# Two key blocks per step, and one wide exponential, in the last query chunk of an attention stage

## The chip, the cores and the metric

The kernel runs on one core of one Trainium2 chip. The metric is the device time of that core in microseconds (us), from launch to end, as the median of several runs; a profiled execution gives in addition a trace, whose span runs from the first to the last instruction.

## The reference, cut to what matters

A graph layer (with GRU cells) is added to `x` of 3327 rows of 128, and then a transformer layer: causal attention with 4 heads of 32 and 2 key/value heads, and a mixture of 8 experts with the best two taken. The change is in the attention alone. There is one batch, so the 3327 rows are one sequence.

```python
scores = jnp.einsum('bhtd,bhsd->bhts', q, k) / jnp.sqrt(jnp.float32(HD))
scores = jnp.where(causal[None, None], scores, jnp.float32(-1e+30))
att = jax.nn.softmax(scores, axis=-1)
y = jnp.einsum('bhts,bhsd->bhtd', att, v).transpose(0, 2, 1, 3).reshape(Bx, Tx, Cx)
x = x + y @ wo.T
```

## The kernel before

The rows are padded to 26 blocks of 128. The stages follow one another in programs of their own: graph layer, GRU, projection to queries and keys, `attention_program`, `experts_program`. Each program writes out one instruction list per engine by hand, with semaphores between them, and a program begins when every engine has finished the one before.

Attention goes by chunks of queries (`QCH`): six chunks of 4 blocks (512 queries) and a last chunk, number 6, of 2 blocks (256 queries, blocks 24 and 25). Within a chunk it goes by steps, listed by `attention_plan`: first the diagonal blocks, then one step for every earlier key block. Chunk 6 has 2 diagonal steps and 24 others; all chunks together have 110.

In a step `n` the scores lie transposed, keys on the partitions and queries along the row, in the PSUM tile `S` of four banks of 512 floats, one bank for each head. `scores(n)` on TensorE (L1508) waits until the exponential of step n-1 has read `S` (`s_e`, L1512). It then issues, for each head, the product of a key block with the queries (L1515), in float32 with a contraction of 32, each head in its own 32 rows of the array. In the trace each such float32 product is two passes, so four heads are eight matmuls. A bf16 product (L1521) with the constant `two` adds the negated row maxima `NR`; diagonal steps add a causal mask (L1526). ScalarE takes one exponential over all four heads (L1576), from `S` to one of two buffers `pt`. While it runs, TensorE does `values(n-1)` (L1539, into `O`) and `sums(n-1)` (L1546, into `D`), each of eight passes with the four heads in four column groups of the array. The order on TensorE is thus scores(n), values(n-1), sums(n-1), scores(n+1).

The row maxima of chunk c+1 are worked out during the steps of chunk c (tasks "max" and "row", L1468 on TensorE, L1616 on VectorE). Chunk 6 has no such tasks, as no chunk follows: only the output projection of chunk 5 (task "proj", L1504 and L1640) in its second step. After the last step VectorE divides (L1651, L1653), the last projection follows, and the program ends. GpSimd meanwhile scatters rows for the first share of the experts to `xtable` (`scatter`, L1717); `experts_program` loads them from there (L1864) once all have landed.

Of the kernel before, what the change touches and what calls it, by code (L numbers as in the profile page):

```python
# [5 lines left out]
P = 128  # L6
# [27 lines left out]
AH, KV, HD = 4, 2, 32  # L34
# [1327 lines left out]
def attention_plan():  # L1362

    steps, tasks = [], []
    for c, (q0, nb) in enumerate(QCH):
        steps += [(c, q0 + i, i) for i in range(nb)] + [(c, kb, None) for kb in range(q0)]  # L1370
    tasks = [[[], [], []] for _ in steps]
    first = [next(n for n, s in enumerate(steps) if s[0] == c) for c in range(len(QCH))] + [len(steps)]
    for c in range(len(QCH) - 1):
        nb = QCH[c + 1][1]
        todo = [("max", c + 1, h, s, kc) for kc in range(c + 2) for h in range(AH) for s in range(nb)]
        slots = [(n, g) for n in range(first[c], first[c + 1] - 1) for g in range(3)]
        for k, task in enumerate(todo):
            n, g = slots[k * len(slots) // len(todo)]
            tasks[n][g].append(task)
        tasks[first[c + 1] - 1][1].append(("row", c + 1))  # L1380
        tasks[first[c + 1] + 1][2].append(("proj", c))
    opening = [("max", 0, h, s, 0) for h in range(AH) for s in range(QCH[0][1])] + [("row", 0)]
    for c in range(EARLY):
        tasks[first[EARLY] + 3 + c][2].append(("turn", c))
    tasks[first[EARLY] + 9][0].append(("logits", 0))
    tasks[first[EARLY] + 17][0].append(("rank", 0))
    closing = [("proj", len(QCH) - 1)]
    number = {}
    for task in opening + [x for groups in tasks for group in groups for x in group] + closing:
        number[task] = len(number)  # L1390
    return steps, first, tasks, opening, closing, number


def attention_program(nc, t, T, E):
# [9 lines left out]
    Q32, K32, QA, KA, V, XL = (T[k] for k in ("Q32", "K32", "QA", "KA", "V", "XL"))  # L1404
    REP = AH // KV
    steps, first, tasks, opening, closing, number = attention_plan()
    width = [nb * P for _, nb in QCH]

    with ExitStack() as ctx:
        sem = lambda name: ctx.enter_context(nc.semaphore("t_" + name))  # L1410
        tile = lambda name, shape, dt=F32: ctx.enter_context(nc.sbuf_tensor("t_" + name, shape, dt))
        S = ctx.enter_context(nc.psum_tensor("t_S", [P, AH, BANK], F32))
        O = ctx.enter_context(nc.psum_tensor("t_O", [P, BANK], F32))
        D = ctx.enter_context(nc.psum_tensor("t_D", [P, BANK], F32))
        M = ctx.enter_context(nc.psum_tensor("t_M", [P, 2, BANK], F32))
        pt = tile("pt", [P, 2, AH, BANK])
# [5 lines left out]
        NR, two = tile("NR", [P, 2, BANK], BF16), T["two"]  # L1422
# [31 lines left out]
        def _(pe):  # L1454
# [51 lines left out]
                m.then_inc(s_m, 1)  # L1506

            def scores(n):  # L1508
                c, kb, i = steps[n]
                q0, col, w = QCH[c][0] * P, 0 if i is None else i * P, width[c]  # L1510
                if n:
                    pe.wait_ge(s_e, n)  # L1512
                for h in range(AH):
                    r = slice(HD * h, HD * (h + 1))
                    pe.matmul(S[:, h, col:w], K32[r, kb * P:(kb + 1) * P], Q32[r, q0 + col:q0 + w],  # L1515
                              start=True, stop=False, tile_position=(HD * h, 0))
                if n == first[c]:
                    pe.wait_ge(s_mr, number["row", c] + 1)
                for h in range(AH):
                    r = slice(HD * h, HD * (h + 1))  # L1520
                    m = pe.matmul(S[:, h, col:w], two[r, :], NR[r, c % 2, col:w],  # L1521
                                  start=False, stop=i is None, tile_position=(HD * h, 0))
                if i is not None:
                    for h in range(AH):
                        for r in range(0, P, HD):
                            m = pe.matmul(S[r:r + HD, h, col:col + P], T["eyeb"][:, r:r + HD], T["cmaskT"][:],  # L1526
                                          start=False, stop=True, tile_position=(0, r))
                m.then_inc(s_s, 1)

            def values(n):  # L1530
                c, kb, i = steps[n]
                col, w = 0 if i is None else i * P, width[c]
                pe.wait_ge(s_e, n + 1)
                if c and n == first[c]:
                    pe.wait_ge(s_os, c)
                for h in range(AH):
                    r = slice(HD * h, HD * (h + 1))
                    g = HD * (h // REP)
                    pe.matmul(O[r, col:w], V[:, kb, g:g + HD], pt[:, n % 2, h, col:w],  # L1539
                              start=n == first[c], stop=False, skip_group_check=True, tile_position=(0, HD * h))  # L1540

            def sums(n):
                c, kb, i = steps[n]
                col, w = 0 if i is None else i * P, width[c]
                for h in range(AH):
                    m = pe.matmul(D[HD * h:HD * (h + 1), col:w], T["ones"][:, 0:HD], pt[:, n % 2, h, col:w],  # L1546
                                  start=n == first[c], stop=False, skip_group_check=True, tile_position=(0, HD * h))
                m.then_inc(s_pv, 1)

            for what in opening:  # L1550
# [1 line left out]
            for n in range(len(steps)):  # L1552
                scores(n)
                for what in tasks[n][0]:
                    task(what)
                if n:
                    values(n - 1)
                for what in tasks[n][1]:
                    task(what)
                if n:  # L1560
                    sums(n - 1)
                for what in tasks[n][2]:
                    task(what)
            values(len(steps) - 1)
            sums(len(steps) - 1)
            for what in closing:
                task(what)

        @block.scalar
        def _(a):  # L1570
            for n, (c, kb, i) in enumerate(steps):
                col, w = 0 if i is None else i * P, width[c]
                a.wait_ge(s_s, n + 1)
                if n >= 2:
                    a.wait_ge(s_pv, n - 1)
                a.activation(pt[:, n % 2, :, col:w], S[:, :, col:w], ACT.Exp,  # L1576
                             scale=float(HD) ** -0.5).then_inc(s_e, 1)
                b0, nb = SHARES[0]
                if n == first[EARLY] + 1:
                    a.wait_ge(s_sq, EARLY)  # L1580
                    a.activation(E["ms"][:, 0:nb], T["squares"][:, 0:nb], ACT.Sqrt, bias=T["eps"][:, 1:2],
                                 scale=1.0 / C).then_inc(E["s_rt"], 1)
                if n == first[EARLY] + 10:
                    a.wait_ge(E["s_ex"], 1)
                    a.activation(E["pr"][:, 0:nb, :], E["pr"][:, 0:nb, :], ACT.Exp).then_inc(E["s_exd"], 1)

        @block.vector
        def _(v):
# [59 lines left out]
            def divide(c):  # L1648
                w = width[c]
                v.wait_ge(s_pv, first[c + 1])  # L1650
                v.reciprocal(rec[:, 0:w], D[:, 0:w]).then_inc(s_rec, 1)  # L1651
                v.wait_ge(s_rec, c + 1)
                v.tensor_tensor(os_[:, 0:w], O[:, 0:w], rec[:, 0:w], ALU.mult).then_inc(s_os, 1)  # L1653
# [1 line left out]
            for what in opening:  # L1655
                task(what)
            first_half, second = choose(v, step, E, 0), place(v, step, E, 0)
            for n, (c, kb, i) in enumerate(steps):
                k = n - first[EARLY] - 2
                if k == 0:  # L1660
                    nb = SHARES[0][1]
                    v.wait_ge(E["s_in"], 64)
                    v.wait_ge(E["s_rt"], 1)
                    step(v.reciprocal(E["scale"][:, 0:nb], E["ms"][:, 0:nb]))
                if 0 <= k < EARLY:
                    b0, nb = QCH[k]
                    v.tensor_tensor(T["R"][:, b0:b0 + nb, :], XL[:, b0:b0 + nb, :],
                                    E["scale"][:, b0:b0 + nb].unsqueeze(2).to_broadcast([P, nb, C]),
                                    ALU.mult).then_inc(E["s_r"], 1)
                for g in range(3):  # L1670
                    if g == 2 and c and n == first[c]:
                        divide(c - 1)
                    for what in tasks[n][g]:
                        task(what)
                if n >= first[EARLY] + 17:
                    next(second, None)
                    next(second, None)
                elif n >= first[EARLY] + 9:
                    next(first_half, None)
# [599 lines left out]
```

## Time and profile before

| | us |
|---|---|
| median of 3 runs | 1633.92 (1633.31 to 1635.62) |
| the profiled execution, its time | 1634.63 |
| the profiled execution, its span | 1632.8 |
| first scores of chunk 6 to the start of its final division | 1368.48 to 1427.97 |
| TensorE busy, whole span | 1444.3 (88%) |
| ScalarE busy, whole span | 657.4 (40%) |

Times in the trace count from the start of the span. A busy share is an average over stages with different limits, so the stretch of chunk 6 has to be read by itself. The granted clock of TensorE is given as a share of 2.4 GHz: 1.00 is 2.4 GHz and 0.50 is 1.2 GHz.

### The profile page before, as it was taken

What the parts mean: (1) busy time and instruction counts of PE and PEld (TensorE: products, weight loads), DVE (VectorE), ACT (ScalarE), POOL (GpSimd) and SP (SyncE); (2) the same over time, 40 slices, a digit from 0 to 9 for tenths busy, and PEclk for the clock granted to TensorE, in tenths of its full rate; (3) what the DMA queues carried; (4) which work ended last, traced back from release to release, by engine and by line L of the source; (5) the groups of instructions that cost most, each with busy time, mean ns of one, the idle gap of its engine ahead of it and who ended that gap; (6) DMA issues with size and microseconds to landing.
All of it is one profiled execution on the core that took longest, in us unless ns stands there. A gap on an engine that the chain in (4) does not pass through costs nothing. (4 is left out here: it accounts for less than half of the span.)

```text
span 1632.8 us, 23250 instructions
## 1 busy us (share of the span) xinstructions
PE 1444.3 (88%) x9630; PEld 711.1 (44%) x9630; DVE 1070.2 (66%) x1487; ACT 657.4 (40%) x585; POOL 101.5 (6%) x109
## 2 busy tenths in 40 slices
PE   4898996879999999999895788898999999989992
PEld 4343346434444444444343343333333333467772
DVE  5555543688888888888277867778676665035654
ACT  3000000477767767767155211343434444533330
POOL 0000000000000000000000000000000003500256
PEclk9899997989999999999896859999999999989996
DMA  4576740242232232220101234000000002111233
GB/s 161 182 248 190 242 137 1 84 149 107 84 110 99 84 118 91 84 84 0 44 0 54 77 90 155 2 2 2 2 1 2 2 1 62 41 52 52 71 84 102
DMA packets 58586, 128.67 MB, mean 79 GB/s; under 512 B 6853, under 2 KB 43757, under 8 KB 54765
## 3 DMA queue, kind: packets, MB, share of 16 engines
q1 hardware_dynamic: 55149, 120.31, 22.3%
q0 software_dynamic: 3328, 6.82, 1.4%
q8 instruction: 79, 1.29, 0.3%
q14 instruction: 30, 0.25, 0.0%
HBM read 109.52 MB, written 13.76 MB: 76 GB/s over the span
## 5 line engine op out<-in xcount | busy, mean ns | idle before, releaser
L646 PE MATMUL m_G<-room,m_hw 128*128 128x512 f32 (+1 forms) x1092 | 442.5, 565 | 6.4 <-DVE room L588 6.4
L646 PEld LDWEIGHTS m_G<-room,m_hw 128*128 128x128 f32 x1092 | 208.5, 191 | 242.4 <-issue 225.7
L1616 DVE TENSOR_REDUCE t_pm<-t_M 128x1 f32<-128x512 f32 (+3 forms) x392 | 232.6, 631 | 108.2 <-PE t_M L1468 71.8
L1576 ACT ACTIVATE t_pt<-t_S 128x2048 f32<-128x2048 f32 (+1 forms) x110 | 168.5, 1532 | 298.3 <-PE t_S L1521 182.4
L313 PE MATMUL a_ps<-a_at,H 128*128 128x512 f32 (+1 forms) x364 | 165.8, 598 | 10.8 <-DVE a_mm L263 10.8
L1468 PE MATMUL t_M<-KA,QA 96*32 96x512 bf16 (+3 forms) x1568 | 140.9, 383 | 33.2 <-DVE t_pm L1616 27.3
L588 DVE TENSOR_TENSOR room<-room 128x3328 f32<-128x3328 f32 x42 | 150.8, 3619 | 6.9 <-ACT room L616 4.2
L582 DVE TENSOR_SCALAR room<-NM,Ecol 128x3328 f32<-128x3328 f32 x52 | 101.6, 1953 | 65.9 <-PE m_G L646 64.1
L1468 PEld LDWEIGHTS t_M<-KA,QA 96*32 96x32 bf16 x1568 | 39.7, 97 | 171.5 <-DVE t_pm L1616 146.5
L1515 PE MATMUL t_S<-Q,K 32*128 32x512 f32 (+3 forms) x880 | 109.3, 567 | 3.0 <-ACT t_pt L1576 0.4
L313 PEld LDWEIGHTS a_ps<-a_at,H 128*128 128x128 f32 x364 | 67.9, 197 | 97.7 <-issue 80.6
L618 ACT ACTIVATE room<-room 128x3328 f32<-128x3328 f32 x26 | 77.4, 2977 | 80.6 <-DVE room L582 80.6
L1539 PE MATMUL t_O<-t_pt,V 128*32 128x512 f32 (+3 forms) x880 | 101.8, 539 | 6.2 <-DVE t_os L1653 6.1
L1546 PE MATMUL t_D<-t_pt,ones 128*32 128x512 f32 (+3 forms) x880 | 99.3, 527 | 0.0
L306 ACT COPY NS<-a_ps 128x1792 f32<-128x1792 f32 (+1 forms) x2 | 3.1, 1546 | 206.8 <-PEq L366 206.8
L621 ACT ACTIVATE room<-NM,EcolN 128x3328 f32<-128x3328 f32 x26 | 80.0, 3075 | 15.2 <-PE m_G L646 15.2
L616 ACT ACTIVATE room<-room 128x3328 f32<-128x3328 f32 x26 | 77.4, 2977 | 20.5 <-DVE room L582 20.5
L1717 POOL DMA_INDIRECT xtable<-R,x_slot x52 | 50.7, 975 | 543.1 <-DVE x_slot L1811 527.9
L260 DVE TENSOR_SCALAR room<-a_at 128x1792 fp8e4<-128x1792 f32 (+1 forms) x52 | 53.4, 1026 | 40.8 <-DMA a_at<-in_adjT 39.9
L624 ACT ACTIVATE room<-room 128x3328 f32<-128x3328 f32 x26 | 77.4, 2978 | 0.8
L1920 DVE TENSOR_TENSOR e_hh<-e_sg,e_ps 128x341 f32<-128x341 f32 x66 | 33.7, 510 | 61.0 <-ACT e_sg L1987 51.9
L1987 ACT ACTIVATE e_sg<-e_ps 128x341 f32<-128x341 f32 x66 | 30.1, 457 | 89.7 <-PE e_ps L2057 89.7
(289 smaller groups left out, 1758.8 us busy)
## 6 DMA issues: line engine op xcount, KB each, us to landing
a_at<-in_adjT SPq DMA_DIRECT2D x26, 896.0 KB, 4.8
room<-in_adjT SPq DMA_DIRECT2D x14, 1664.0 KB, 6.6
a_at<-in_adjT SPq DMA_DIRECT2D x26, 768.0 KB, 4.3
XR<-in_adjT SPq DMA_DIRECT2D x6, 1664.0 KB, 7.1
H<-in_adjT SPq DMA_DIRECT2D x6, 1664.0 KB, 7.0
e_xt<-xtable SPq DMA_DIRECT2D x15, 256.0 KB, 3.0
ytable<-e_y SPq DMA_DIRECT2D x15, 256.0 KB, 2.4
q_cs<-in_rope SPq DMA_DIRECT2D x1, 3328.0 KB, 11.0
```

Of the source, the lines that this page charges most:

```text
L313: m = pe.matmul(ps[:, a:a + w], H[:, b.row, :], at[:, b.slot, a:a + w], start=b.start, stop=False, skip_group_check=True)
L582: v.tensor_scalar(ys[n % NY], NM[:, h, :], Ecol[:, b * EROWS + h:b * EROWS + h + 1], 0.0, ALU.add, ALU.min).then_inc(s_z, 1)
L588: v.tensor_tensor(ys[n % NY], ys[n % NY], slots[b % NA], ALU.mult).then_inc(s_w, 1)
L616: a.activation(ys[n % NY], ys[n % NY], ACT.Exp).then_inc(s_y, 1)
L621: a.activation(ys[(n + 2) % NY], NM[:, 2, :], ACT.Relu, scale=-1.0, bias=EcolN[:, b * EROWS + 2:b * EROWS + 3]).then_inc(s_relu, 1)
L646: m = pe.matmul(G[:, k, 0:w], hw[:, b % 2, h * C:(h + 1) * C], ys[n % NY][:, c0:c0 + w], start=(n == 0), stop=(n == HEADS * NB - 1), skip_ ...
L1468: m = pe.matmul(bank[r:r + HD, 0:w], QA[0:STACK, h, q + r:q + r + HD], KA[0:STACK, h // REP, kc * BANK:kc * BANK + w], start=True, stop=no ...
L1515: pe.matmul(S[:, h, col:w], K32[r, kb * P:(kb + 1) * P], Q32[r, q0 + col:q0 + w], start=True, stop=False, tile_position=(HD * h, 0))
L1539: pe.matmul(O[r, col:w], V[:, kb, g:g + HD], pt[:, n % 2, h, col:w], start=n == first[c], stop=False, skip_group_check=True, tile_position ...
L1546: m = pe.matmul(D[HD * h:HD * (h + 1), col:w], T["ones"][:, 0:HD], pt[:, n % 2, h, col:w], start=n == first[c], stop=False, skip_group_che ...
L1576: a.activation(pt[:, n % 2, :, col:w], S[:, :, col:w], ACT.Exp, scale=float(HD) ** -0.5).then_inc(s_e, 1)
L1616: v.tensor_reduce(pm[:, kc, h, s:s + 1], bank[:, 0:w], AX, ALU.max).then_inc(s_mr, 1)
```

## The change

In a chunk of 2 blocks a step that is not diagonal takes two key blocks (`each = 4 // nb`), so chunk 6 has 2 + 12 steps and attention 98. The scores of the second block go to columns 256 to 511 of each head's bank, beside those of the first. Their first matmul does not set the start flag, as that of the first block has set it for the bank. The product with `NR` is one matmul per head of 512 columns, which reads the 256 columns twice through a broadcast. The exponential covers 128x2048 in place of 128x1024. `values` and `sums` run over both blocks. For the chunks of 4 blocks `each` is 1, and their instructions stay as they were.

```diff
-        steps += [(c, q0 + i, i) for i in range(nb)] + [(c, kb, None) for kb in range(q0)]
+        each = 4 // nb
+        steps += [(c, [q0 + i], i) for i in range(nb)] + [(c, [kb + j for j in range(each)], None)
+                                                          for kb in range(0, q0, each)]
...
             def scores(n):
-                c, kb, i = steps[n]
+                c, blocks, i = steps[n]
                 q0, col, w = QCH[c][0] * P, 0 if i is None else i * P, width[c]
+                count = len(blocks)
                 if n:
                     pe.wait_ge(s_e, n)
-                for h in range(AH):
-                    r = slice(HD * h, HD * (h + 1))
-                    pe.matmul(S[:, h, col:w], K32[r, kb * P:(kb + 1) * P], Q32[r, q0 + col:q0 + w],
-                              start=True, stop=False, tile_position=(HD * h, 0))
+                for j, kb in enumerate(blocks):
+                    for h in range(AH):
+                        r = slice(HD * h, HD * (h + 1))
+                        pe.matmul(S[:, h, j * w + col:(j + 1) * w], K32[r, kb * P:(kb + 1) * P],
+                                  Q32[r, q0 + col:q0 + w], start=j == 0, stop=False, skip_group_check=True,
+                                  tile_position=(HD * h, 0))
...
-                    m = pe.matmul(S[:, h, col:w], two[r, :], NR[r, c % 2, col:w],
-                                  start=False, stop=i is None, tile_position=(HD * h, 0))
+                    rows = NR[r, c % 2, col:w].unsqueeze(1).to_broadcast([HD, count, w - col])
+                    m = pe.matmul(S[:, h, col:col + count * (w - col)].rearrange("p (j q) -> p j q", j=count),
+                                  two[r, :], rows, start=False, stop=i is None, skip_group_check=True,
+                                  tile_position=(HD * h, 0))
...
             def values(n):
-                for h in range(AH):
+                for j, kb in enumerate(blocks):
+                    for h in range(AH):
...
-                    pe.matmul(O[r, col:w], V[:, kb, g:g + HD], pt[:, n % 2, h, col:w],
+                        pe.matmul(O[r, col:w], V[:, kb, g:g + HD], pt[:, n % 2, h, j * w + col:(j + 1) * w],
...
             def sums(n):
-                for h in range(AH):
-                    m = pe.matmul(D[HD * h:HD * (h + 1), col:w], T["ones"][:, 0:HD], pt[:, n % 2, h, col:w],
+                for j in range(len(blocks)):
+                    for h in range(AH):
+                        m = pe.matmul(D[HD * h:HD * (h + 1), col:w], T["ones"][:, 0:HD],
+                                      pt[:, n % 2, h, j * w + col:(j + 1) * w], start=n == first[c], stop=False,
...
         def _(a):
-            for n, (c, kb, i) in enumerate(steps):
-                col, w = 0 if i is None else i * P, width[c]
+            for n, (c, blocks, i) in enumerate(steps):
+                col, w = 0 if i is None else i * P, len(blocks) * width[c]
```

## Rows read from the trace of the kernel before

**Rows 1.** The page, part 1: busy us, share of the span, instructions.

```profile
PE 1444.3 (88%) x9630; PEld 711.1 (44%) x9630; DVE 1070.2 (66%) x1487; ACT 657.4 (40%) x585; POOL 101.5 (6%) x109
```

**Rows 2.** Timeline of the last two steps of chunk 6 (start us, us, engine, instruction).

```profile
1422.95 0.31 PEld L1515 LDWEIGHTS t_S<-Q,K 32*128 32x128 f32 x8 [0.60 <-ACT t_pt L1576]
...
1423.48 0.29 PE L1521 MATMUL t_S<-t_NR,two 32*128 32x256 bf16 x4
...
1423.70 0.64 PE L1539 MATMUL t_O<-t_pt,V 128*32 128x256 f32 x8
1423.81 1.02 ACT L1576 ACTIVATE t_pt<-t_S 128x1024 f32<-128x1024 f32 x1 [0.92 <-PE t_S L1521]
...
1424.16 0.61 PE L1546 MATMUL t_D<-t_pt,ones 128*32 128x256 f32 x8
1424.89 0.31 PEld L1515 LDWEIGHTS t_S<-Q,K 32*128 32x128 f32 x8 [0.60 <-ACT t_pt L1576]
...
1426.83 0.16 PEld L1539 LDWEIGHTS t_O<-t_pt,V 128*32 128x32 f32 x8 [0.60 <-ACT t_pt L1576]
```

**Rows 3.** Waits between 1382 and 1427 us: total us, times, longest.

```profile
ACT t_pt L1576 <- PE t_S L1521: 29.3, 24, 8.2
```

**Rows 4.** Timeline of 512-wide steps at the end of chunk 5 and after.

```profile
1364.98 0.31 PEld L1515 LDWEIGHTS t_S<-Q,K 32*128 32x128 f32 x8 [0.84 <-ACT t_pt L1576]
...
1365.95 0.39 PE L1521 MATMUL t_S<-t_NR,two 32*128 32x512 bf16 x4
...
1366.27 1.07 PE L1539 MATMUL t_O<-t_pt,V 128*32 128x512 f32 x8
1366.38 1.88 ACT L1576 ACTIVATE t_pt<-t_S 128x2048 f32<-128x2048 f32 x1 [1.52 <-PE t_S L1521]
...
1369.47 1.03 PE L1539 MATMUL t_O<-t_pt,V 128*32 128x512 f32 x8
...
1370.33 1.03 PE L1546 MATMUL t_D<-t_pt,ones 128*32 128x512 f32 x8
...
1371.29 0.31 PEld L1515 LDWEIGHTS t_S<-Q,K 32*128 32x128 f32 x8 [0.84 <-ACT t_pt L1576]
```

**Rows 5.** Groups of instructions, shapes apart, 1382 to 1426.8 us (busy us, mean ns).

```profile
L1515 PEld LDWEIGHTS t_S<-Q,K 32*128 32x128 f32 x184 | 7.2, 182 | 13.7 <-ACT t_pt L1576 13.7
```

**Rows 6.** Timeline of the first two steps after the diagonal in chunk 6.

```profile
1379.60 0.52 PEld L1515 LDWEIGHTS t_S<-Q,K 32*128 32x128 f32 x8 [0.22 <-issue]
...
1380.62 0.44 PE L1521 MATMUL t_S<-t_NR,two 32*128 32x256 bf16 x4
...
1381.10 1.02 ACT L1576 ACTIVATE t_pt<-t_S 128x1024 f32<-128x1024 f32 x1 [8.24 <-PE t_S L1521]
...
1384.12 0.71 PE L1515 MATMUL t_S<-Q,K 32*128 32x256 f32 x8
```

**Rows 7.** Stretches: us, busy us (x instructions) by engine, PEclk, DMA share, GB/s.

```profile
1380.00:1381.00 1.00, 1.00 (x15) 0.30 (x11) 0.97 (x6) 0.00 (x0) 0.70 (x2) 0.50 0.16 49
1381.00:1382.00 1.00, 0.99 (x20) 0.58 (x16) 0.37 (x4) 0.90 (x1) 0.99 (x1) 0.61 0.24 70
1405.00:1427.00 22.00, 20.59 (x320) 9.43 (x316) 0.00 (x0) 11.69 (x12) 9.61 (x10) 1.00 0.11 35
1440.00:1445.00 5.00, 4.83 (x17) 3.05 (x15) 1.49 (x3) 1.75 (x4) 0.00 (x0) 0.68 0.00 0
```

**Rows 8.** Timeline from the last sums to the first load and matmul of the experts.

```profile
1427.97 1.76 DVE L1651 RECIPROCAL t_rec<-t_D 128x256 f32<-128x256 f32 x1 [46.60 <-PE t_D L1546]
...
1432.54 4.57 SPq L1864 DMA_DIRECT2D e_xt<-xtable  x4
...
1435.63 1.09 PE L2028 MATMUL e_ps<-eye,e_xt 128*128 128x128 f32 x4 [4.61 <-DMA e_xt<-xtable]
```

**Rows 9.** Last scatter of the first share on GpSimd, and its line's DMAs to landing.

```profile
1416.44 0.96 POOL L1717 DMA_INDIRECT xtable<-R,x_slot  x1 [0.31 <-issue]
...
DMA to landing us min/median/max: 2.2/2.2/4.9
```

More of the change, by code:

```diff
@@ L1526, in scores @@
                             m = pe.matmul(S[r:r + HD, h, col:col + P], T["eyeb"][:, r:r + HD], T["cmaskT"][:],
-                                          start=False, stop=True, tile_position=(0, r))
+                                          start=False, stop=True, skip_group_check=True, tile_position=(0, r))
                 m.then_inc(s_s, 1)
             def values(n):
-                c, kb, i = steps[n]
+                c, blocks, i = steps[n]
                 col, w = 0 if i is None else i * P, width[c]
@@ L1535, in values @@
                     pe.wait_ge(s_os, c)
-                for h in range(AH):
-                    r = slice(HD * h, HD * (h + 1))
-                    g = HD * (h // REP)
-                    pe.matmul(O[r, col:w], V[:, kb, g:g + HD], pt[:, n % 2, h, col:w],
-                              start=n == first[c], stop=False, skip_group_check=True, tile_position=(0, HD * h))
+                for j, kb in enumerate(blocks):
+                    for h in range(AH):
+                        r = slice(HD * h, HD * (h + 1))
+                        g = HD * (h // REP)
+                        pe.matmul(O[r, col:w], V[:, kb, g:g + HD], pt[:, n % 2, h, j * w + col:(j + 1) * w],
+                                  start=n == first[c], stop=False, skip_group_check=True, tile_position=(0, HD * h))
             def sums(n):
-                c, kb, i = steps[n]
+                c, blocks, i = steps[n]
                 col, w = 0 if i is None else i * P, width[c]
-                for h in range(AH):
-                    m = pe.matmul(D[HD * h:HD * (h + 1), col:w], T["ones"][:, 0:HD], pt[:, n % 2, h, col:w],
-                                  start=n == first[c], stop=False, skip_group_check=True, tile_position=(0, HD * h))
+                for j in range(len(blocks)):
+                    for h in range(AH):
+                        m = pe.matmul(D[HD * h:HD * (h + 1), col:w], T["ones"][:, 0:HD],
+                                      pt[:, n % 2, h, j * w + col:(j + 1) * w], start=n == first[c], stop=False,
+                                      skip_group_check=True, tile_position=(0, HD * h))
                 m.then_inc(s_pv, 1)
@@ L1657, in _ @@
             first_half, second = choose(v, step, E, 0), place(v, step, E, 0)
-            for n, (c, kb, i) in enumerate(steps):
+            for n, (c, _, i) in enumerate(steps):
                 k = n - first[EARLY] - 2
```

## Prediction

> **What bounds the kernel now.** I read the page first. TensorE is busy for 88% of the span and ScalarE for 40% [rows 1], which suggests a kernel bound by TensorE. That is an average over all stages, so I went on to the stretch that the change touches, the 24 steps of chunk 6 after the diagonal.
>
> The timeline there shows the same step over and over [rows 2]. Scores begin at 1422.95, the product with `NR` at 1423.48, `values` at 1423.70, the exponential at 1423.81, `sums` at 1424.16, and the next scores at 1424.89. A step is 1.94 us. What ends the wait ahead of the next scores is the exponential: 1423.81 + 1.02 = 1424.83, and the scores start 0.06 us later. The exponential in turn starts 0.86 us after the scores of its own step do. So the loop that sets the pace is scores (0.86), exponential (1.02), semaphore (0.06), sum 1.94. `values` and `sums` of the step before lie beside the exponential and cost nothing. The waits tell the same: ScalarE waits for the scores in all 24 steps, 29.3 us in total [rows 3], and the weight loads of the scores wait 13.7 us for the exponential [rows 5]. There is one score tile, so the two engines take turns. Each turn has fixed parts: the first weight load, the way from TensorE to ScalarE, ScalarE's start, and the way back.
>
> **The change, part by part.**
>
> *The exponential.* Twelve of 128x2048 replace 24 of 128x1024. The first shape takes 1.88 us, in the 512-wide steps of chunk 5 [rows 4], the second 1.02 [rows 2]. Per pair of blocks that is 1.88 in place of 2.04, 0.16 less.
>
> *The scores.* For a pair, each of the four row groups takes four float32 passes of 256 columns and then one bf16 pass of 512. A 512-wide step has as many columns, in two passes of 512 and one bf16 pass. There the exponential starts 1366.38 - 1364.98 = 1.40 us after the scores [rows 4]. A 256-wide step has 0.53 us from scores to the `NR` product, a 512-wide one 0.97 [rows 4, 2], so 256 more columns per head cost 0.44 and the fixed part is 0.09. I take 1.40 for the pair as well, that is, the second block's key weights load under the passes of the first.
>
> Does a load hide there? The trace has no change from one key block to the next within a step, so I bound it. From below it costs nothing: the eight passes of a step already go in two rounds over the same four row groups, each with its own load, and the figures above (0.09 fixed, 0.44 per two rounds of 256 columns) leave no load of 0.18 us [rows 5] between them. From above, each of the two extra rounds waits one load of 0.18, which makes 1.40 + 0.36 = 1.76. I take the lower end, as the row groups and the kind of weights are the same as in the two rounds shown.
>
> The Trainium skill ("TensorE: Matmul & The Clock Gate", section "Part 3: Packing small matmuls") says that a weight load overlaps running matmuls only where its row group is another one. By that rule the second block's loads would wait, which is the upper end, a start of the exponential after 1.76 us and a gain near zero (a rival below). The two rounds of a step as the rows show them do not agree with it.
>
> *The loop of a pair.* 1.40 + 1.88 + 0.06 = 3.34 us, against 2 x 1.94 = 3.88. The saving is 0.54 per pair: 0.16 in ScalarE, 0.06 for one way back, and 0.32 in the scores (2 x 0.86 - 1.40).
>
> *`values` and `sums`.* They double per step and stay beside the exponential, if they fit. For 512-wide operands `values` takes 1370.33 - 1369.47 = 0.86 until `sums` starts, and `sums` 0.96 until the next scores; the scores take 0.97 and the `NR` product 0.32 until `values` [rows 4]. TensorE's own work per pair is therefore 0.97 + 0.32 + 0.86 + 0.96 = 3.11 us, under the 3.34 of the loop by 0.23. So the cover holds, but most of the slack is used. If every change of weights within a group cost the 0.09 of a group's start, `values` and `sums` with one more change each and the scores with one more, the work is 3.38; as the scores' share also delays the exponential, the loop is then 3.43.
>
> *Everything else.* The four `NR` matmuls per step become 12 x 4 in place of 24 x 4, of twice the columns, and lie within the 1.40. The broadcast read, the start flag and the buffers `pt` add no wait: the exponential of step n needs the sums of n-2, which come before the scores of n. No VectorE, GpSimd or DMA instruction moves. The tasks of chunk 5 keep their steps.
>
> *The sum, from 1379.60.* The first step after the diagonal runs at the low clock: 0.50 between 1380 and 1381, and it rises at about 1381.8 (0.61 over 1381 to 1382) [rows 7]. Its exponential starts 1381.10 - 1379.60 = 1.50 us after the scores [rows 6]. Two more rounds at half clock are 2 x 0.44 = 0.88, and the longer `NR` product some 0.11, as it straddles the rise. The first wide exponential thus starts at 1382.09, ends at 1383.97, and the next scores start at 1384.03. Before, two steps got to 1384.12 [rows 6], so the first pair gains 0.1 only. The other 22 steps take 1426.83 - 1384.12 = 42.71 [rows 2, 6]; eleven pairs take 11 x 3.34 = 36.74, a gain of 5.97. At the end the last exponential has two blocks' `values` and `sums` behind it that nothing covers: two more rounds each, 2 x 0.44 = 0.88 lost. Sum: 0.1 + 5.97 - 0.88 = 5.2 us less.
>
> *What comes after.* The division starts at 1427.97 and would start at 1422.8. The experts begin with a load at 1432.54 [rows 8] that needs the scatter on GpSimd. The last scatter starts at 1416.44 and lands 0.96 + 2.2 later, at 1419.6 [rows 9]. That leaves 12.9 us, so 5.2 can be passed on whole. One thing moves besides: the clock is low when the experts start, from their first matmul at 1435.63 [rows 8] until about 1443.2 (0.68 over 1440 to 1445) [rows 7], 7.6 us. If the time until the rise differs after the shift by 1.5 us either way, work at half clock changes by up to 0.75. I take zero and keep that for the range.
>
> Against the profiled execution's 1634.63 (span 1632.8 and 1.8 around it) this gives 1629.4. The profiled run is 0.7 above the median of the three runs, 1633.92; against the median it is 1628.7, which I give.
>
> **The rivals.**
>
> *TensorE becomes the bound or nearly so (chance 0.12).* The slack of 0.23 speaks for it. The loop is then 3.43: gain 42.71 - 11 x 3.43 = 4.98, less 0.09 in the first pair (0.1 becomes 0.0) and 0.88 + 0.18 at the end, 3.9 us; 1630.0. Still faster.
>
> *The second block's key weights don't load under the first's passes (chance 0.06).* The loop is 1.76 + 1.88 + 0.06 = 3.70: gain 42.71 - 40.70 = 2.0, the first pair loses 0.3, the end 0.88; 0.8 us, so 1633.1, no change. Against it stand the two rounds that already follow each other.
>
> *The gain is not passed on (chance 0.03).* Something with a fixed date holds the experts until 1432.5; then 1633.9. The scatter is the only candidate that I found, and it is 12.9 us early.
>
> *Slower: the four row groups lose their overlap for the second block (chance 0.03).* Its place is the second block's eight passes, if they, written without a start flag behind the first block's into the same banks, go one by one. A round of four costs 0.22, so eight alone cost 1.76 in place of 0.44, and the loop 3.34 + 1.32 = 4.66: 11 x 4.66 = 51.3, 8.6 lost, the first pair and the end make it 10.7, so 1644.6. With x more per pair the gain is 5.2 - 12x: none from 0.43, slower by 0.2% from 0.71. Against it: the second of today's two passes also goes on without a start into the same bank, and overlaps.
>
> **How the numbers follow.** The forecast, with its loop near 3.34, has 0.76. 0.2% of the time is 3.3 us, about what a measurement can tell from no change. The forecast and the first rival are both beyond it (0.88); I give faster 0.87, as a loop above 3.5 would fall short. Same is 0.10, slower 0.03. The range of the likeliest case is 1627.0 to 1630.5: the sum, 0.75 for the clock after it, and about 0.8 for the spread of the runs shown. To hold 8 in 10 I take the first rival in, up to 1631.2, and a little more below, 1626.6.
>
> **What would show it.** In the profile after: 12 exponentials of 128x2048 more and 24 of 128x1024 fewer, each wide one 1.88; scores to exponential 1.40; starts of the scores 3.34 apart; the weight loads of the scores still waiting for the exponential, not for TensorE; the division near 1422.8 and the experts' first load near 1427.3. Wrong would be a step of 3.6 or more, an exponential that starts more than 1.5 us after its scores, a last `sums` well over 0.9 later than the count above, or a low clock inside the pairs (it was 1.00 from 1405 to 1427 [rows 7]).

## The result, and the profile after

The changed kernel takes 1627.14 us (median of 6 runs, 1623.51 to 1628.61) against 1633.62 (6 runs, 1632.18 to 1635.62) for the kernel before. The ratio of the runs is 0.9956 with a 95% interval of 0.9943 to 0.9968, a gain of 7.2 us (5.2 to 9.3) where 5.2 was forecast. The median itself lies inside the range of the forecast; the ratio, applied to 1633.62, gives 1626.4, just under its low end, 1626.6. The profiled execution took 1628.61 (span 1626.8), 6.0 us less than that of before. So the direction and the mechanism came as forecast, and the size is what has to be explained.

The timeline of the changed kernel shows the first pair, two pairs of the regular part, the end of the chunk and the start of the experts (start us, us, engine, instruction).

```profile
1379.98 2.09 PE L1519 MATMUL t_S<-Q,K 32*128 32x256 f32 x16
...
1382.44 1.88 ACT L1586 ACTIVATE t_pt<-t_S 128x2048 f32<-128x2048 f32 x1 [9.20 <-PE t_S L1527]
...
1384.37 1.15 PE L1519 MATMUL t_S<-Q,K 32*128 32x256 f32 x16 [1.41 <-ACT t_pt L1586]
...
1411.03 0.74 PEld L1519 LDWEIGHTS t_S<-Q,K 32*128 32x128 f32 x16 [0.59 <-ACT t_pt L1586]
...
1412.32 1.07 PE L1547 MATMUL t_O<-t_pt,V 128*32 128x256 f32 x16
1412.43 1.88 ACT L1586 ACTIVATE t_pt<-t_S 128x2048 f32<-128x2048 f32 x1 [1.46 <-PE t_S L1527]
...
1413.21 1.05 PE L1555 MATMUL t_D<-t_pt,ones 128*32 128x256 f32 x16
...
1414.36 0.74 PEld L1519 LDWEIGHTS t_S<-Q,K 32*128 32x128 f32 x16 [0.59 <-ACT t_pt L1586]
...
1421.03 0.59 PEld L1547 LDWEIGHTS t_O<-t_pt,V 128*32 128x32 f32 x16 [0.59 <-ACT t_pt L1586]
...
1423.03 1.76 DVE L1661 RECIPROCAL t_rec<-t_D 128x256 f32<-128x256 f32 x1 [41.29 <-PE t_D L1555]
...
1427.60 4.36 SPq L1874 DMA_DIRECT2D e_xt<-xtable  x4
...
1430.49 1.09 PE L2038 MATMUL e_ps<-eye,e_xt 128*128 128x128 f32 x4 [4.41 <-DMA e_xt<-xtable]
...
1436.81 0.74 PE L2067 MATMUL e_ps<-partm,e_xT 128*128 x2
...
1439.20 0.93 PE L2087 MATMUL e_ps<-KA,e_hT 128*128 x6 [0.17 <-DVE e_hT L1937]
```

A regular pair is 1414.36 - 1411.03 = 3.33 us, against 1.94 for each single step [rows 2]. The exponential starts 1.40 after the scores, takes 1.88, and the next scores follow 0.05 behind it: they still wait for the exponential, not for TensorE. At the end, 2.00 us go from the last exponential to the division, where before it was 1427.97 - 1426.83 = 1.14 [rows 2, 8]. The division starts at 1423.03 and the experts' first load at 1427.60, where 1422.8 and 1427.3 were forecast. The waits of the changed kernel (total us, times, longest) say the same as those of before [rows 3]: ScalarE now waits 12 times for the scores, 4.1 us less in total.

```profile
ACT t_pt L1586 <- PE t_S L1527: 25.2, 12, 9.2
```

The stretches of the changed kernel answer to [rows 7] (us, busy us by engine, then TensorE's granted clock).

```profile
1381.00:1382.00 1.00, 1.00 (x16) 0.52 (x8) 0.75 (x8) 0.00 (x0) 0.70 (x2) 0.50 0.23 70
1382.00:1383.00 1.00, 0.96 (x24) 0.38 (x16) 0.00 (x0) 0.56 (x1) 0.69 (x2) 0.93 0.11 37
1385.00:1421.00 36.00, 34.85 (x568) 18.92 (x560) 0.00 (x0) 20.65 (x11) 24.89 (x26) 1.00 0.16 51
1435.00:1440.00 5.00, 4.83 (x23) 3.44 (x22) 1.93 (x4) 2.06 (x4) 0.00 (x0) 0.82 0.02 3
```

The clock is full in all regular pairs. It rises in the first pair only at about 1382.15, and after the restart of the experts at about 1436.8, 6.3 us after their first matmul at 1430.49. Before, the second time was 7.6 [rows 7, 8].

Where the 6.0 us of the profiled pair lie can be read off five dates:

| stretch | before | after | difference |
|---|---|---|---|
| start of the span to the division of chunk 5 (L1651 before, L1661 after) | 1371.51 | 1371.88 | +0.37 |
| from there to the last division | 56.46 | 51.15 | -5.31 |
| to the experts' first matmul (L2028, L2038) | 7.66 | 7.46 | -0.20 |
| to the first product of `hT` (L2077, L2087) | 9.36 | 8.71 | -0.65 |
| to the end of the span | 187.8 | 187.6 | -0.2 |

The second row is the change itself, and 5.31 is the forecast 5.2 to 0.1. The third and fourth, 0.85 together, lie behind it. For the fourth these rows of the kernel before stand against 1436.81 and 1439.20 above:

```profile
1442.00 1.34 PE L2057 MATMUL e_ps<-partm,e_xT 128*128 x2
...
1444.99 0.93 PE L2077 MATMUL e_ps<-KA,e_hT 128*128 x6 [0.17 <-DVE e_hT L1927]
```

The first of them is for the same two matmuls as at 1436.81, 6.37 us after the experts' first matmul before and 6.32 after. They took 1.34 us at the low clock and 0.74 at the full one, which is most of the 0.65.

### The profile page after: what moved, and what is told of

Same layout as the page of the kernel before. It is cut to its first block and busy times, and to the rows that moved or that the text cites. A ratio compares the mean times of both kernels' runs of the same rounds, so it can differ in the third digit from the quotient of the medians.

```text
span 1626.8 us, 23130 instructions
## 1 busy us (share of the span) xinstructions
PE 1438.8 (88%) x9582; PEld 712.2 (44%) x9582; DVE 1070.9 (66%) x1487; ACT 655.2 (40%) x573; POOL 101.1 (6%) x109
```

## The experiments

In what follows "reciprocal to reciprocal" is the second row of that table, "the restart" is the experts' first matmul, and "restart to `hT`" is the fourth row. Each run's ratio is to runs of the kernel before in the same measurement.

**The changed kernel once more.** No edit.

> The changed kernel once more, unaltered. In the profile so far attention is 5.3 us shorter and the rest 0.7 us. Theory A (the surplus over 5.3 us hangs on the date at which the experts start, by the time for which TensorE's clock stays low after its restart): in this profile the low stretch after the restart differs from 6.3 us only if the restart falls otherwise, and start of chunk 6 to final division is 54.2 us again; ratio 0.9955 to 0.9970. Theory B (something ahead of chunk 6 became faster): chunk 6 starts before 1368.5 us in this profile.

The ratio is 0.9972 (0.9961 to 0.9983), 4.6 us, less than the first time. Reciprocal to reciprocal is 1422.03 - 1370.86 = 51.17 us, the same as in the first profile. The restart to `hT` is 8.74, with 6.3 us at the low clock. The division of chunk 5 starts at 1370.86, 1.0 earlier than in the first profile, and chunk 6 at 1367.83, which was to be the sign of theory B. The second profile of the kernel before (below) has chunk 6 at 1366.90, so an early date does not belong to the change and tells nothing for B. Nothing that the change touches differs between the two profiles of the changed kernel, but the two measurements are 2.6 us apart.

**The wide exponential cut in two.**

```diff
-                a.activation(pt[:, n % 2, :, col:w], S[:, :, col:w], ACT.Exp,
-                             scale=float(HD) ** -0.5).then_inc(s_e, 1)
+                for j in range(len(blocks)):
+                    at = slice(j * width[c] + col, (j + 1) * width[c])
+                    m = a.activation(pt[:, n % 2, :, at], S[:, :, at], ACT.Exp, scale=float(HD) ** -0.5)
+                m.then_inc(s_e, 1)
```

> The changed kernel with the wide exponential cut in two of 128x1024, one for each key block, both after the scores of both blocks. It takes back one fixed part of an exponential per pair, 0.16 us by the two durations (2 x 1.02 - 1.88). Theory A (ScalarE sets the pace of a pair): loop 3.33 + 0.16 = 3.49 us, 1.9 us more than the changed kernel in all. Rival (TensorE's own 3.11 us per pair sets the pace): loop unchanged at 3.33.

Timeline of the kernel with two exponentials:

```profile
1405.98 0.74 PEld L1519 LDWEIGHTS t_S<-Q,K 32*128 32x128 f32 x16 [0.65 <-ACT t_pt L1588]
...
1407.39 1.94 ACT L1588 ACTIVATE t_pt<-t_S 128x1024 f32<-128x1024 f32 x2 [1.46 <-PE t_S L1527]
...
1409.38 0.74 PEld L1519 LDWEIGHTS t_S<-Q,K 32*128 32x128 f32 x16 [0.65 <-ACT t_pt L1588]
```

The loop is 3.40 in these rows and 3.39 on the mean, 0.06 longer and not 0.16: the two together take 1.94, as they overlap by 0.10. So ScalarE sets the pace, since its 0.06 is paid in full in every pair. Of a pair's gain of 0.55 only 0.06 is due to the one wide exponential. The rest comes with the scores of two blocks in one step: 0.32 in the scores (2 x 0.86 - 1.40), some 0.06 for one way back, and the 0.10 by which exponentials that follow each other directly overlap. Reciprocal to reciprocal is 51.89, and the ratio 0.9979 (0.9969 to 0.9989).

**The scores by head.**

```diff
-                for j, kb in enumerate(blocks):
-                    for h in range(AH):
+                for h in range(AH):
+                    for j, kb in enumerate(blocks):
```

> The changed kernel with the two loops of the scores swapped: for each head both key blocks, so that four passes in a row go to one row group. Theory A (the row groups overlap whatever the order in which passes are issued): 1.40 us from scores to exponential, no change of the time. Rival (a pass waits for the weights of its own row group and holds up those behind it): the second block's rounds lose their overlap, up to 1.3 us more per pair, 1.40 becomes 2.7 and the kernel is up to 16 us slower than the changed one.

Timeline of the kernel with the loops swapped:

```profile
1396.10 1.17 PE L1519 MATMUL t_S<-Q,K 32*128 32x256 f32 x16
1397.07 0.42 PE L1527 MATMUL t_S<-t_NR,two 32*128 32x512 bf16 x4
...
1397.52 1.88 ACT L1586 ACTIVATE t_pt<-t_S 128x2048 f32<-128x2048 f32 x1 [1.48 <-PE t_S L1527]
...
1399.45 1.17 PE L1519 MATMUL t_S<-Q,K 32*128 32x256 f32 x16
```

The exponential starts 1.42 after the scores, the loop is 3.35. Four passes in a row for one row group hold up the others by 0.02 us and no more, so the rival that the row groups lose their overlap has no place even in this order. The ratio is 0.9965 (0.9954 to 0.9977), not to be told from the changed kernel. In this profile reciprocal to reciprocal is 50.16, 1.0 less than in the changed kernel although its loop is longer. The low clock that sets in during the wait for the division of chunk 5 lasted 3.4 us in this execution, half of the 6.8 in the three profiles of the changed kernel.

**The last reciprocal three times more.**

```diff
+                for _ in range(3 if c == len(QCH) - 1 else 0):
+                    step(v.reciprocal(rec[:, 0:w], D[:, 0:w]))
                 v.reciprocal(rec[:, 0:w], D[:, 0:w]).then_inc(s_rec, 1)
```

> The changed kernel with the reciprocal of the last division done three times more (the same values again), 3 x 1.8 = 5.4 us of delay, so that the experts start at about the date of the kernel before, while attention's steps stay paired. Theory A (the surplus hangs on the date of the start): the low clock after the restart lasts about 7.6 us again, and the kernel takes the time of the kernel before to within 0.1%, ratio 1.000. Theory B (something else in the changed kernel is faster): it stays 0.7 to 2 us below the kernel before, ratio 0.9988 to 0.9995, and the low stretch stays at 6.3 us.

The ratio is 0.9996 (0.9987 to 1.0004): with the 5.4 us given back the kernel is as fast as before to 0.7 us, and nothing else in the program has become faster by more than 2 us. The ratio alone does not tell A from B, as its interval holds what either expected. The restart to the clock's rise is 7.2 us and the restart to `hT` 9.16, both longer than in the changed kernel, as theory A has it; the expected 7.6 was a little high. The test is not clean: TensorE idles 5.4 us longer here, and the clock falls 9.9 us ahead of the restart, against 2.6 in the kernel before.

**The kernel before once more.** No edit.

> The kernel before once more, unaltered. Theory C (two executions of one kernel differ by what the clock grants ahead of and in the stretch, so that 2 us between forecast and measurement is the spread of the measurement): the ratio to the kernel before is within 0.9985 to 1.0015 of 1, and in this profile the 24 steps still go 1.94 us apart, while the date of chunk 6 differs by 1 us or more from 1368.5. Rival (the chip repeats to some tenths, and the surplus belongs to the change): the ratio is within 0.05% of 1, and the stages fall on the same dates to 0.4 us.

The ratio is 0.9999 (0.9990 to 1.0008). Timeline of that execution:

```profile
1369.92 3.36 DVE L1651 RECIPROCAL t_rec<-t_D 128x512 f32<-128x512 f32 x1 [2.47 <-PE t_D L1546]
...
1426.39 1.76 DVE L1651 RECIPROCAL t_rec<-t_D 128x256 f32<-128x256 f32 x1 [46.60 <-PE t_D L1546]
...
1433.78 1.09 PE L2028 MATMUL e_ps<-eye,e_xt 128*128 128x128 f32 x4 [4.35 <-DMA e_xt<-xtable]
```

Reciprocal to reciprocal is 56.47 (56.46 in the first profile), the restart to `hT` 9.36 again. What differs is the date of the division of chunk 5, 1369.92 against 1371.51, with the same instructions ahead of it. This is as theory C has it: two executions of one kernel are 1.6 us apart ahead of chunk 6. The ratio fits the rival too; the dates decide. Behind chunk 6 the two are not quite equal: from the last division to the restart they take 7.66 and 7.39 us, so the 0.20 in the third row of the table is within what one kernel does.

**One more group of passes per pair.**

```diff
+                if len(blocks) == 2 and n > first[c] + 3:
+                    k = number["proj", c - 1]
+                    pe.wait_ge(s_mr, k)
+                    for h in range(AH):
+                        pe.matmul(M[HD * h:HD * (h + 1), (k + 1) % 2, 0:w], T["ones"][:, 0:HD], pt[:, n % 2, h, 0:w],
+                                  start=True, stop=True, skip_group_check=True, tile_position=(0, HD * h))
```

> The changed kernel with one more group of eight float32 passes of 256 columns (0.43 us) per pair ahead of the sums, from the third pair on, into a bank of M that nobody reads. By the forecast's own sum TensorE has 3.11 us of work per pair against a loop of 3.33, so the added 0.43 is paid only for what exceeds the slack: loop 3.54, and some 2.1 us more in ten pairs plus 0.43 at the end. If the slack was misjudged and TensorE already sets the pace, the loop is 3.76.

Timeline of that kernel:

```profile
1411.37 0.74 PEld L1519 LDWEIGHTS t_S<-Q,K 32*128 32x128 f32 x16 [0.41 <-ACT t_pt L1592]
...
1412.78 1.88 ACT L1592 ACTIVATE t_pt<-t_S 128x2048 f32<-128x2048 f32 x1 [1.71 <-PE t_S L1527]
...
1413.55 0.61 PE L1557 MATMUL t_M<-t_pt,ones 128*32 128x256 f32 x8
...
1414.96 0.74 PEld L1519 LDWEIGHTS t_S<-Q,K 32*128 32x128 f32 x16 [0.41 <-ACT t_pt L1592]
```

The loop is 3.59, against 3.54 expected. The exponential ends at 1414.66 and the scores start 0.30 later, so here TensorE sets the pace, although the row still names the exponential as what ended the wait. Of the added 0.43 us, 0.26 is paid and 0.17 was slack; TensorE's own work per pair is thus 3.16, against 3.11 in the forecast's sum. The cover of `values` and `sums` is real and nearly used up. The ratio is 0.9986 (0.9976 to 0.9996).

**Filling the wait for the division of chunk 5.** The added matmuls write to a bank that nobody reads before it is written again.

```diff
+                if c == len(QCH) - 1 and n == first[c]:
+                    k = number["proj", c - 1]
+                    pe.wait_ge(s_mr, k)
+                    for _ in range(15):
+                        pe.matmul(M[:, k % 2, :], T["oneb"][:], NR[:, c % 2, :], start=True, stop=True)
                 if c and n == first[c]:
                     pe.wait_ge(s_os, c)
```

> The changed kernel with 15 matmuls of 512 columns (3.2 us, result not read) put on TensorE in the second step of chunk 6, where it idles 3.6 us for the division of chunk 5. If the low clock there is what makes the first pair gain only 0.1 us, the clock stays at 1.00 (or falls for a shorter time), the first pair takes 3.3 to 3.5 us instead of 4.4, and reciprocal to reciprocal (51.15 us in the changed kernel) is 48.5 to 49.5. If the low clock costs nothing there, it stays at 51.2.

Timeline of that kernel from the wait to the second pair, and then two stretches of it with the granted clock:

```profile
1370.24 3.41 PE L1545 MATMUL t_M<-t_NR,oneb 128*128 128x512 bf16 x15
...
1375.86 1.15 PE L1519 MATMUL t_S<-Q,K 32*128 32x256 f32 x16
...
1379.20 1.15 PE L1519 MATMUL t_S<-Q,K 32*128 32x256 f32 x16 [1.40 <-ACT t_pt L1591]
```

```profile
1372.00:1376.00 4.00, 3.88 (x36) 2.09 (x38) 1.72 (x3) 0.00 (x0) 3.09 (x4) 1.00 0.51 150
1376.00:1378.00 2.00, 1.80 (x36) 1.07 (x36) 1.60 (x9) 0.73 (x1) 1.39 (x3) 1.00 0.17 55
```

The clock stays at 2.4 GHz, the first pair takes 3.34 and not 4.39, and reciprocal to reciprocal is 48.23, 2.9 less. Of these, 1.05 are in the first pair and 1.87 ahead of it: from the division to the first pair's scores it takes 6.23 us and not 8.10. The ratio is 0.9947 (0.9934 to 0.9961). The restart to `hT` is 9.36 here, so 0.65 of the 2.9 is lost again behind attention.

**Filling all three waits, with pairs and without.** The first kernel adds to the last one the following; the second is the kernel before with the same three fillings. The wait for the experts' weights moves ahead of the fillings, as these read them.

```diff
                     pe.wait_ge(s_in, 16)
+                    for _ in range(10 if c == len(QCH) - 1 else 0):
+                        pe.matmul(bank[:], T["oneb"][:], NR[:, c % 2, :], start=True, stop=True)
                     pe.wait_ge(s_os, c + 1)
...
             pe.wait_ge(E["s_slot"], 1)
-            bank0(("take", 0))
             pe.wait_ge(s_w, 16 * (2 + nt))
+            for _ in range(4):
+                pe.matmul(ps[:, 7, 0:HID], T["eye"][:], w1[:, 0, :], start=True, stop=True)
+            bank0(("take", 0))
```

> As the one before, and with 10 such matmuls where TensorE waits for the last division, and 4 float32 matmuls of 341 columns where the experts wait for their first rows. Theory A: each us of low clock after the restart of the experts costs 0.5 us, as restart to rise went with restart to the first product of hT (6.27 with 8.71, 7.20 with 9.16, 7.59 with 9.36 us). If the filling shortens the low stretch by 4 to 6 us, that distance falls to 6 to 7 us and the kernel takes 3 to 5 us less than the changed kernel, ratio to the kernel before 0.993 to 0.995. Rival (the low clock is not what costs there): the distance stays at 8.3 or more.

> The kernel before, with the same filling matmuls as the kernel that has them in all three places, but its 24 single steps. With the clock full in the first steps the pairs gain 12 x 0.55 - 0.88 = 5.7 us. The forecast's sum then says that reciprocal to reciprocal is 48.23 + 5.7 = 53.9 us, and the restart to the first product of hT 6.1 us as in the filled pair kernel; ratio to the kernel before 0.9955 to 0.9970. If filling and pairs take the same time away (the rival), it is as fast as the filled pair kernel, 0.993.

With pairs the restart to `hT` is 6.10 us and the ratio 0.9929 (0.9915 to 0.9943), 1621.84 us: the fastest version, 11 to 12 us below the kernel before. Part of it is given back: the fillings ahead of the experts run almost wholly at the low clock (4.22 us, against 2.53 at the full clock in the kernel without pairs), and the restart comes 8.76 us after the last division, against 7.46 in the changed kernel. Of the expected 3 to 5 us against the changed kernel, reciprocal to reciprocal brings 2.9. From the last division to the first product of `hT` it takes 8.76 + 6.10 = 14.86 us, against 7.46 + 8.71 = 16.17 in the changed kernel, 1.3 more. That makes 4.2.

Without pairs the ratio is 0.9961 (0.9947 to 0.9975). Timeline of the kernel before with fillings:

```profile
1370.03 3.36 DVE L1658 RECIPROCAL t_rec<-t_D 128x512 f32<-128x512 f32 x1 [2.47 <-PE t_D L1553]
...
1423.99 1.76 DVE L1658 RECIPROCAL t_rec<-t_D 128x256 f32<-128x256 f32 x1 [45.97 <-PE t_D L1553]
```

Reciprocal to reciprocal is 53.96, against 53.9 expected and 48.23 with pairs. The difference, 5.73, is the change measured without any low clock in the stretch, where twelve pairs at the measured 0.55 and the forecast's end give 12 x 0.55 - 0.88 = 5.7. Behind attention this kernel is the faster one: its clock never falls there, the restart to `hT` is 6.16 us, and from the last division to the first product of `hT` it takes 13.65 us against 14.86 with pairs. So not all of the 5.73 reaches the end.

**The changed kernel a third time.** No edit.

> The changed kernel a third time. Its first measurement gave 0.9956 and the second 0.9972. Theory C (the surplus of the first over the forecast 5.2 us, ratio 0.9968, is the spread between executions): the three average to 0.9960 to 0.9972, and this profile has 51.15 us from reciprocal to reciprocal if the low clock in the stall lasts 6.8 us, 50.2 if 3.4. Rival (the change gains 7 us and the second measurement was the outlier): this one is at 0.9956 or lower again.

The ratio is 0.9960 (0.9945 to 0.9974). Reciprocal to reciprocal is 1421.75 - 1370.60 = 51.15, the restart to `hT` 8.63. The three ratios, 0.9956, 0.9972 and 0.9960, average to 0.9963, in the band of theory C. The interval of this one ratio holds the rival's 0.9956 as well; all runs together, further below, do not hold a gain of 7.2 us.

## Why the prediction was right or wrong

*What bounds the stretch: right.* The loop of scores, exponential and the way back set the pace before and sets it after, 3.33 against 3.34 forecast.

*The scores of two blocks: right.* 1.40 us until the exponential. The weight loads of the second block cost nothing, also where four passes in a row go to one row group (1.42). The rule of the Trainium skill that was set against this ("TensorE: Matmul & The Clock Gate", section "Part 3: Packing small matmuls") would have given 1.76, and is not what these profiles show.

*The exponential: right in sum, too generous in its share.* One wide one saves 0.16 by the single durations, but two in a row overlap by 0.10, so against two exponentials within a pair it is worth 0.06.

*The cover of `values` and `sums`: right, with 0.17 of slack and not 0.23.*

*First pair and end: right.* The first pair took 4.39 against 4.43 worked out, and the end lost 0.86 against 0.88.

*The sum for attention: right.* 5.31 in the first profile, 5.29 and 5.31 in the two others when set against the 56.46 of before. One of its conditions was luck: it took for granted that the low clock in the wait for the division lasts as long in both kernels. It did in these five profiles, two of the kernel before and three of the changed one, with 6.8 us each, but three variants of the changed kernel had 3.4 there.

*What comes after: this is the step that failed.* The prediction put the experts' start into its sum with zero, and 0.75 into its range as a bound either way. It named the place, the time at the low clock after the restart, but left out of the sum what shortens it: 6.3, 6.3 and 6.1 us in three profiles of the changed kernel, against 7.6 and 7.9 in two of the kernel before. The restart to `hT` moves with it, 8.71, 8.74 and 8.63 against 9.36 and 9.36. Over all kernels run, 5.4 us at the low clock go with 8.25 and 7.6 with 9.36, 0.5 us for each us; beyond 7.6, in two profiles with 7.7 and 7.9, nothing is added. The term is 0.6 to 0.7. With it the forecast's 5.2 becomes 5.8 to 5.9. It does not belong to the pairs as such: the kernel with pairs and the filled first wait, which restarts 4.9 us sooner still, has 7.7 us at the low clock and 9.36 again. Nor does the date of the restart alone decide: the kernel with the loops swapped restarts at the same date (1425.66, against 1425.64) and has 6.1 us and 8.62. In the two profiles of the kernel before and the three of the changed one the whole low stretch lasts 10.2 us; it begins 2.4 to 2.6 us ahead of the restart before and 3.9 to 4.1 in the changed kernel. Why it begins at another distance was not tried and stays open.

*The width of the range: the second half of the miss.* It allowed 0.8 for the spread of the runs, read from three runs. The 78 runs of the kernel before in all measurements go from 1629.28 to 1636.53, and the 21 of the changed one from 1623.11 to 1629.95. Their means are 1633.16 and 1627.27, a difference of 5.9 (with twice its standard error 5.0 to 6.8). That agrees with attention's 5.3 and the 0.6 to 0.7 behind it; the 7.2 of the first measurement had 1.3 of spread in it. The three later measurements ran on three chips, on which the kernel before has means of 1633.0, 1633.2 and 1633.1, so the chips are alike to 0.2. The interval holds 5.2 too, so it is the profiles that show the term behind attention, not the times. That the spread comes from the clock is shown for two places: the wait for the division of chunk 5 (51.15 us, or 49.95 to 50.16 where the low clock was half as long, and 48.23 without it) and the restart. Ahead of chunk 6 the dates differ by up to 3.8 us between executions of the same instructions (1368.06 to 1371.88). That this too is the clock was not tried.

## What to carry to other kernels

Where two engines take turns over one buffer, each turn pays fixed parts; making the turn longer saves them as long as the work hidden beside it still fits, and a sum over the loop from rows of both widths gave the gain in the stretch here to a tenth of a us. When such a gain ends ahead of a stretch in which TensorE restarts from idle, its clock there is a term of its own, and cheap matmuls in the waits can be worth as much as the change (here the kernel before with three fillings came to 0.9961 of its time, the changed kernel to 0.9963). With a few us at stake, the spread has to be taken from many runs, not from three.

## What the runs showed of the hardware

Filling a wait of 3.5 us with matmuls whose result is not read kept the granted clock at 1.00, where it had fallen to 0.50 for 3.4 to 6.8 us; 3.4 us of such work took 2.9 us off the stretch. After the experts' restart each us at the low clock, between 5.4 and 7.6, cost 0.5 us; without any (6.10 to 6.16 us to `hT`) the first 5.4 cost 2.1 together. Two exponentials of 128x1024 back to back took 1.94 us together, 1.02 each alone.
